# Means of two norms computed ahead of their rows, and a third slot for loads

**Profiler page.** One profiled execution on the slowest core, in us unless ns is written; L12 is line 12 of the kernel. 1 busy time (PEld: TensorE's weight loads), 2 busy tenths in 40 slices (PEclk: granted clock), 3 DMA queues, 4 the chain that ended last, 5 costly groups with the idle time before them and its releaser, 6 DMA issues.

```text
span 278.5 us, 3891 instructions; the slowest of 8 cores (275.6 to 278.5 us)
## 1 busy us (share of the span) xinstructions
PE 239.3 (86%) x1354; PEld 206.8 (74%) x1354; DVE 174.3 (63%) x528; ACT 136.4 (49%) x261; POOL 121.4 (44%) x75
## 2 busy tenths in 40 slices
PE   7899999999999999999999899910008699999995
PEld 6898999997989998988896666610008697766795
DVE  2787335634689684883544688888888833882221
ACT  4799555263287685785984350043325134623120
POOL 8207553367037343462441049866676509005000
PEclk9999999999999999999999999985557979999999
DMA  6995340009300000000499300335485407500001
GB/s 141 294 321 161 113 127 1 0 16 318 120 0 2 0 0 2 1 0 2 134 302 265 119 1 2 107 111 198 137 292 157 146 2 239 165 0 2 0 2 29
DMA packets 10203, 28.08 MB, mean 101 GB/s; under 512 B 1432, under 2 KB 4832, under 8 KB 9800
## 3 DMA queue, kind: packets, MB, share of 16 engines
q1 hardware_dynamic: 10184, 27.83, 32.3%
HBM read 27.62 MB, written 0.20 MB: 100 GB/s over the span
## 4 chain that ended last, share of the span: by engine, by line
PE 61%; POOL 11%; DMA 10%; DVE 6%; ACT 6%; SPq 3%; issue 2%; POOLq 0%; DVEq 0%; ACTq 0%
PE ps L140 11%; PE ps L142 10%; PE ps L141 10%; DMA t_raw<-in_wuT 5%; PE ps L1540 4%; PE ps L860 4%; POOL t_halves L1155 3%; POOL t_up_lo L1155 3%; PE ps L919 3%; PE ps L916 3%; PE ps L917 3%; DMA gates<-in_gates 3%; DMA t_raw<-in_ctxT 2%; PE ps L1506 2%; PE ps L1553 2%
## 5 line engine op out<-in xcount | busy, mean ns | idle before, releaser
L522 POOL TENSOR_TENSOR a_early<-a_p,a_early 128x400 fp32r<-128x400 f32 x29 | 33.3, 1149 | 46.9 <-ACT a_early L632 46.8
L701 DVE TENSOR_REDUCE a_maxima<-ps 100x1 f32<-100x384 f32 (+1 forms) x64 | 34.7, 556 | 10.5 <-PE ps L860 9.5
L279 PE MATMUL ps<-ident 128*128 128x128 f32 x104 | 15.4, 316 | 29.1 <-DVE t_col_factors L1351 27.5
L279 PEld LDWEIGHTS ps<-ident 128*128 128x128 f32 x104 | 14.7, 227 | 29.5 <-DVE t_col_factors L1351 27.6
L641 ACT ACTIVATE a_p<-ps 128x400 f32<-128x400 f32 (+1 forms) x52 | 26.2, 503 | 15.9 <-PE ps L142 15.4
L632 ACT ACTIVATE a_early<-a_p 128x400 fp32r<-128x400 f32 (+1 forms) x52 | 27.5, 531 | 0.0
L501 POOL TENSOR_TENSOR a_wq_lo<-a_raw,a_wq_hi 128x1536 fp32r<-128x1536 f32 x4 | 14.0, 3504 | 28.6 <-ACT a_wq_hi L593 28.6
L860 PE MATMUL ps<-a_k_hi,a_q_hi 96*100 96x384 f32 (+1 forms) x64 | 22.3, 350 | 0.6 <-DVE a_maxima L701 0.5
L685 DVE TENSOR_TENSOR a_k_lo<-ps,a_k_hi 96x384 fp32r<-96x384 f32 (+3 forms) x24 | 13.4, 559 | 12.4 <-ACT a_k_hi L558 12.1
L140 PE MATMUL ps<-a_wkv_hi,a_early 128*128 128x384 f32 (+2 forms) x58 | 20.2, 349 | 0.0
L722 DVE TENSOR_TENSOR a_early<-a_p,a_early 128x400 fp32r<-128x400 f32 (+1 forms) x23 | 13.6, 590 | 10.4 <-ACT a_early L632 10.1
(11 more groups left out here) (295 smaller groups left out, 650.2 us busy)
## 6 DMA issues: line engine op xcount, KB each, us to landing
a_raw<-in_wqT SPq DMA_DIRECT2D x4, 768.0 KB, 7.3
a_raw<-in_woT SPq DMA_DIRECT2D x1, 3072.0 KB, 12.5
t_raw<-in_ctxT SPq DMA_DIRECT2D x4, 722.0 KB, 8.3
t_raw<-in_wgT SPq DMA_DIRECT2D x4, 688.0 KB, 4.0
t_raw<-in_wuT SPq DMA_DIRECT2D x4, 688.0 KB, 4.2
t_rows<-in_ctx SPq DMA_DIRECT2D x1, 2048.0 KB
a_raw<-in_ctxT SPq DMA_DIRECT2D x8, 192.0 KB, 6.4
t_work<-in_wdT SPq DMA_DIRECT2D x1, 1536.0 KB, 9.0
```

Of the source, the lines that this page charges most:

```text
L279: pe.matmul(self.ps[:, bank, 0:128], self.ident[:, :], self.ident[:, :], start=True, stop=True)
L522: nc.gpsimd.tensor_tensor(low, of, high.bitcast(F32), ALU.subtract).then_inc(p_lo_ready, 1)
L701: nc.vector.tensor_reduce(maxima[:, i * G + g, c:c + 1], ps[0:T, turn_bank(use), 0:CHUNKS[c][1]], AX.X, ALU.max).then_inc(rough_max, 1)
```

**Old kernel.**

- median of 3 runs: 280.19 us
- the profiled execution, own time: 280.31 us
- its span on the slowest core: 278.5 us
- spans of the 8 cores: 275.6 to 278.5 us
- PE busy: 239.3 us (86%)
- DVE busy: 174.3 us (63%)
- ACT busy: 136.4 us (49%)
- POOL busy: 121.4 us (44%)
- chain that ended last: PE 61%, POOL 11%, DMA 10%, DVE 6%, ACT 6%

**Computes.**

```python
x = x + tanh(g_xattn[0]) * L0_xattn(layernorm(x), ctx, ...)   # 16 heads
x = x + tanh(g_ffn[0])   * L0_ffn(layernorm(x), ...)          # Sinkhorn, 4 streams of 128
x = x + tanh(g_xattn[1]) * L1_xattn(layernorm(x), ctx, ...)   # one head, width 512
x = x + tanh(g_ffn[1])   * L1_ffn(layernorm(x), ...)          # width 1376

# L0_ffn: H_res is a 4x4 matrix for each latent after 50 Sinkhorn steps, mixed with the identity
x_mixed = einsum('btij,btjc->btic', H_res, x_streams)
y_distributed = einsum('btc,btn->btnc', y, H_post)
return (x_mixed + y_distributed).reshape(B, T, nC)

# L1_xattn
scores = einsum('btd,bpd->btp', text @ Wq.T + bq, features @ Wk.T + bk) * scale
attended = einsum('btp,bpd->btd', softmax(scores), features)

# L1_ffn
h = silu(xf @ W_gate.T) * (xf @ W_up.T)
y = h @ W_down.T
```

**Modification.** A third load slot lies in the part of `rows` (the context rows used for weighing) that is loaded last; so only 5 tiles of rows are loaded early, the others after the twelfth piece, and GpSimd does its share of the mixing after the twelfth piece instead of the tenth. Each context row gets one more column that holds its sum over 512 numbers; ScalarE makes the sums of eight tiles and VectorE those of four, and the weighing product carries that column, so that its result holds 512 times the mean of the attended row. The mean of a mixed row is worked out by ScalarE from the sums of the streams and the 4x4 matrix. Each half of the rows is centred as soon as it is there. The variance and its reciprocal root follow later. The first gate and up block is reordered: it starts with the first half of the rows, and the second half is turned within it. Identity products stand one by one beside the mixing, and those ahead of the last norm's transposes are gone.

```diff
-STAGE_SLOTS = 2
-
-EARLY_ROWS = 8
+STAGE_SLOTS = 3
+
+EARLY_ROWS = 5
 DOWN_PIECE = PIECES.index(("down", 0))
 
-LATE_PIECE = DOWN_PIECE + STAGE_SLOTS
+STAGED_DOWN = 2
+LATE_PIECE = DOWN_PIECE + STAGED_DOWN
+SUMMED_BY_DVE = range(EARLY_ROWS, EARLY_ROWS + 4)
...
-WARM_START, WARM_LOOP, WARM_MIX, WARM_NORM, WARM_BETWEEN = 6, 22, 14, 6, 4
+WARM_START, WARM_LOOP, WARM_BETWEEN = 6, 22, 4
...
-        rows = s.context_rows = sb("rows", [128, NF, D])
-        raw = s.raw = sb("raw", [128, STAGE_SLOTS * CTX])
+
+        rows = s.context_rows = sb("rows", [128, NF, 1 + D])
+        raw = sb("raw", [128, 2 * CTX])
+
+        s.slots = [raw[:, 0:CTX], raw[:, CTX:2 * CTX], rows[:, :, :].rearrange("p f d -> p (f d)")[:, EARLY_ROWS * (1 + D):EARLY_ROWS * (1 + D) + CTX]]
...
+        def attended(bank, h):
+
+            return ps[0:T, bank, 1 - h:1 - h + HALF]
...
             for i in range(STAGE_SLOTS, LATE_PIECE):
-                if i == NK + 4:
+                sp.wait_ge(piece_lo, i - STAGE_SLOTS + 1)
+                s.stage(sp, i)
+                if i == LATE_PIECE - 1:
+                    sp.wait_ge(piece_lo, DOWN_PIECE)
                     full = CTX // 128
-                    sp.dma_start(rows[:, EARLY_ROWS:full, :], a["ctx"][EARLY_ROWS * 128:full * 128, :].rearrange("(f p) d -> p f d", p=128)).then_inc(s.rows_in, 16)
-                    sp.dma_start(rows[0:CTX - full * 128, full, :], a["ctx"][full * 128:CTX, :]).then_inc(s.rows_in, 16)
-                if i == DOWN_PIECE:
+                    sp.dma_start(rows[:, EARLY_ROWS:full, 1:], a["ctx"][EARLY_ROWS * 128:full * 128, :].rearrange("(f p) d -> p f d", p=128)).then_inc(s.rows_in, 16)
+                    sp.dma_start(rows[0:CTX - full * 128, full, 1:], a["ctx"][full * 128:CTX, :]).then_inc(s.rows_in, 16)
                     sp.wait_ge(f_done, NK)
...
-                if i == DOWN_PIECE - STAGE_SLOTS:
+                if i == DOWN_PIECE:
...
+            def sum_row(t):
+
+                n = FT[t][1]
+                tile = rows[0:n, t, 1:1 + D]
+                nc.scalar.activation(tile, tile, ACT.Copy, accum_out=rows[0:n, t, 0:1]).then_inc(row_sums_ready, 1)
+
+            for i in range(DOWN_PIECE):
                 high_piece(i)
-                if i > NK + 1:
+                if i >= DOWN_PIECE - EARLY_ROWS:
+                    act.wait_ge(s.early_rows_in, 16)
+                    sum_row(i - DOWN_PIECE + EARLY_ROWS)
+                if NK + 1 < i < 2 * NK + 2:
                     k = i - NK - 2
                     act.wait_ge(combine_done, k + 1)
                     nc.scalar.activation(combined[:, k, :], ps[:, COMBINE_BANKS[k], :], ACT.Copy).then_inc(combined_ready, 1)
+                if i == NK:
+                    act.wait_ge(base_chain, 9)
+                    for j in range(STREAMS):
+                        nc.scalar.activation(ps[0:T, BRANCH_BANK, j * SW:(j + 1) * SW], xn_streams[:, j, :], ACT.Copy,
+                                             accum_out=stream_sums[:, j:j + 1]).then_inc(streams_summed, 1)
+                    act.wait_ge(streams_summed, STREAMS)
+                    nc.scalar.activation(ps[0:T, BRANCH_BANK, :], s.x[:, :], ACT.Copy, accum_out=part_sums[:, STREAMS:]).then_inc(base_held, 1)
                 if i == 2 * NK + 1:
                     act.wait_ge(terms_done, 1)
                     nc.scalar.activation(bias_terms[:, :, :], ps[:, TERM_BANK, 0:2 * NK].rearrange("p (v k) -> p v k", k=NK),
                                          ACT.Copy).then_inc(terms_ready, 1)
 
-            act.wait_ge(base_chain, 8)
-            nc.scalar.activation(base_sum, x_streams[:, 0:STREAMS - 1, :], ACT.Copy).then_inc(base_held, 1)
-
-            s.estimate_root(act, s.mv[:, 1:2], s.eps[:, 0:1], s.var_ready, 3, 2)
+            act.wait_ge(sunk, 1)
+            for j in range(STREAMS):
+                nc.scalar.activation(parts[:, j * STREAMS:(j + 1) * STREAMS], sink[:, :, j], ACT.Identity, scale=stream_sums[:, j:j + 1],
+                                     accum_out=part_sums[:, j:j + 1]).then_inc(parts_summed, 1)
+            act.wait_ge(parts_summed, STREAMS)
+            act.wait_ge(base_held, 1)
+            nc.scalar.activation(parts[:, 0:STREAMS + 1], part_sums[:, :], ACT.Copy, scale=1.0 / D, accum_out=mixed_mean[:, :]).then_inc(mixed_mean_ready, 1)
             for h, bank in enumerate(MIXED_BANKS):
                 act.wait_ge(s.rows_turned, 3 + h)
                 nc.scalar.activation(xT[:, 2 * h:2 * h + 2, :], s.turned_half(bank), ACT.Copy).then_inc(s.xT_ready, 1)
+            s.estimate_root(act, s.mv[:, 1:2], s.eps[:, 0:1], s.var_ready, 3, 2)
...
-            for i in range(DOWN_PIECE - STAGE_SLOTS, DOWN_PIECE):
-                high_piece(i)
+            act.wait_ge(s.rows_in, 32)
+            for t in range(SUMMED_BY_DVE.stop, NF):
+                sum_row(t)
...
+            def centre_mixed(h, done):
+
+                half = slice(h * HALF, (h + 1) * HALF)
+                dve.wait_ge(mixed, done)
+                dve.wait_ge(mixed_mean_ready, 1)
+                dve.wait_ge(base_chain, 10)
+                nc.vector.tensor_scalar(s.xn[:, half], s.x[:, half], mixed_mean[:, :], None, ALU.subtract).then_inc(s.rows_ready, 1)
+
             count = 0
             for j in range(STREAMS):
                 for i in range(STREAMS - 1):
                     if j:
                         dve.wait_ge(mixed, count - STREAMS + 2)
                     to = x_streams if j == STREAMS - 1 else base_sum
+                    if (j, i) == (STREAMS - 1, 2):
+                        centre_mixed(0, count)
                     nc.vector.scalar_tensor_tensor(out=to[:, i, :], in0=xn_streams[:, j, :], scalar=sink[:, i, j:j + 1],
                                                    in1=base_sum[:, i, :], op0=ALU.mult, op1=ALU.add).then_inc(mixed, 1)
                     count += 1
-            dve.wait_ge(mixed, count)
             dve.wait_ge(pool_mixed, 1)
+            centre_mixed(1, count)
 
             s.count_halves()
-            s.centre_halves(dve, 2, 1)
+            s.aggregate(dve)
+            dve.wait_ge(s.var_ready, 3)
+            s.link(dve, nc.vector.tensor_scalar(s.var[:, :], s.mv[:, 1:2], LN_EPS, None, ALU.add))
+            s.refine_root(dve, s.rstd[:, :], s.var[:, :], s.root_ready, 4)
...
+            dve.wait_ge(s.rows_in, 32)
+            summed = slice(SUMMED_BY_DVE.start, SUMMED_BY_DVE.stop)
+            nc.vector.tensor_reduce(rows[:, summed, 0], rows[:, summed, 1:], AX.X, ALU.add).then_inc(row_sums_ready, 1)
...
+            s.count(nc.vector.tensor_scalar(mean_gain[:, :], gain[:, :], 1.0 / D, None, ALU.mult))
...
-                s.link(dve, nc.vector.scalar_tensor_tensor(out=half, in0=ps[0:T, bank, 0:HALF], scalar=gain[:, 0:1], in1=half, op0=ALU.mult, op1=ALU.add))
-            for h, bank in enumerate(WEIGHED[1][1]):
-                dve.wait_ge(weighed, h + 3)
-                s.add_half(dve, h, ps[0:T, bank, 0:HALF], gain[:, 1:2])
-
-            s.centre_halves(dve, 3, 2, ff_scale_ready)
-            for h, bank in enumerate(ATTENDED_BANKS):
+                s.count(nc.vector.scalar_tensor_tensor(out=half, in0=attended(bank, h), scalar=gain[:, 0:1], in1=half, op0=ALU.mult, op1=ALU.add))
+                if h == 0:
+                    dve.wait_ge(s.chain, s.links)
+                    s.link(dve, nc.vector.scalar_tensor_tensor(out=mean[:, :], in0=ps[0:T, bank, 0:1], scalar=mean_gain[:, 0:1], in1=s.mv[:, 0:1], op0=ALU.mult, op1=ALU.add))
+
+            def low_rows(h):
                 half = slice(2 * h, 2 * h + 2)
                 dve.wait_ge(x_hi_ready, h + 1)
-                nc.vector.tensor_tensor(x_lo[:, half, :], s.turned_half(bank), x_hi[:, half, :].bitcast(F32), ALU.subtract).then_inc(x_lo_ready, 1)
+                nc.vector.tensor_tensor(x_lo[:, half, :], s.turned_half(ATTENDED_BANKS[h]), x_hi[:, half, :].bitcast(F32), ALU.subtract).then_inc(x_lo_ready, 1)
+
+            for h, bank in enumerate(WEIGHED[1][1]):
+                half = slice(h * HALF, (h + 1) * HALF)
+                dve.wait_ge(weighed, h + 3)
+                dve.wait_ge(s.chain, s.links)
+                if h == 0:
+                    s.count(nc.vector.scalar_tensor_tensor(out=mean[:, :], in0=ps[0:T, bank, 0:1], scalar=mean_gain[:, 1:2], in1=mean[:, :], op0=ALU.mult, op1=ALU.add))
+                s.link(dve, nc.vector.scalar_tensor_tensor(out=s.x[:, half], in0=attended(bank, h), scalar=gain[:, 1:2], in1=s.x[:, half], op0=ALU.mult, op1=ALU.add))
+                nc.vector.tensor_scalar(s.xn[:, half], s.x[:, half], mean[:, :], None, ALU.subtract).then_inc(s.rows_ready, 1)
+                if h == 0:
+                    s.count(nc.vector.bn_stats(s.stats[:, 0, :], s.x[:, half]))
+            low_rows(0)
+            s.count(nc.vector.bn_stats(s.stats[:, 1, :], s.x[:, HALF:D]))
+            low_rows(1)
+            s.aggregate(dve)
+            dve.wait_ge(s.var_ready, 4)
```

(102 more changed lines are left out.)

**Forecast.** Two stretches were taken to matter: from the Sinkhorn loop's end to the score products, and the last norm. Gains of 2.1 + 0.4 + 1.9 = 4.4 us gave 275.8 us, range 273.9 to 278.2.

**Outcome.** The edit saved 0.9% of the run time.

The kernel after takes 277.92 us (median of 5 runs) against 280.19 us: a ratio of 0.991, 95% interval 0.9881 to 0.9938. That is 2.27 us faster. The profiled execution took 277.80 us, with a span of 275.7 us on core 7, the core that ended last; the span of before was 278.5 us on core 3.

A forecast was written before the change was run, and what follows sets the result against it.

The forecast's parts named there:

- GpSimd with a third slot: Before the mixing: GpSimd's pieces come close to its own 3.1 us instead of 4.4, freeing about 10 us for two more.
- The outcome that was feared: Loads keep the 4.4 us pace, twelve pieces end near 226.1 us, mixing 8.8 us late: about 284.6 us; chance of slower 0.07.
- Combined products near 220.6 us, 2.1 us gained: After the Sinkhorn loop: first half centred before VectorE's last mixing product, so combined products start near 220.6 instead of 222.72 us.
- The root "still without a wait" behind three quarters of the products: In the combined products: the reciprocal root moves behind three quarters of them, still without a wait.
- The clock, counted as 0.4 us: Combined products run at granted clock 0.61; nearer identity products may keep it up, for up to 1 us, 0.4 counted.
- The last norm, 1.9 us: Last norm: known mean lets the first half turn before the last weighing product; 2.54 us returned, less 0.5.
- The small charge for VectorE: Last norm: part of the 0.5 us taken off, shared with the second half's transposes, for two small mean operations on VectorE.
- Row sums beside the scores: Row sums, on ScalarE and in one VectorE reduction, fall beside the score products and cost nothing on the path.

**Why the prediction was right and where it was wrong.**

The kernel became 2.27 us faster, 280.19 to 277.92 us. The forecast was 4.4 us and 275.8 us: the direction and the range (273.9 to 278.2 us) held, the sum was twice too large. The main cause of the gain is in two parts. The new last norm, with its known mean, saves about 1.6 us on every core: with the last norm alone put back, the tail, the stretch from the 4x4 matrix at the end of the Sinkhorn loop to the last update, rose from 55.8 to 57.4 us on all eight cores. And extra losses that some cores had in the profiled execution before are gone: 1.62 us on three cores where TensorE's granted clock fell, 0.2 to 0.65 us on three where GpSimd was late. The early centring of the mixed rows, which was to bring 2.1 us, brings 0.13 us to a core without such a loss. The step that failed is the one that let the reciprocal root move behind three quarters of the combined products without a wait.

- **GpSimd with a third slot.** Forecast: close to its own 3.1 us for a piece, so that twelve pieces fit before the Sinkhorn loop ends. Right: on core 3 the last four pieces came 3.05 us apart and GpSimd then waited 5.68 us for the matrix, on all eight cores 3.2 to 5.7 us. With only the old mean of the mixed rows put back, and so with the third slot, the first combined product came 5.77 us after the matrix on all eight cores; before it was 5.95 to 6.42 us on the three late ones. The outcome that was feared, a pace of 4.4 us and 284.6 us in all, did not come.
- **Combined products near 220.6 us, 2.1 us gained.** They started at 220.41 us on the same core, 2.31 us earlier. But 0.43 us of that is a matrix that came sooner, and 0.65 us was GpSimd's lateness on that core; on a core without it the step is 1.23 us (5.77 to 4.54 us after the matrix).
- **The root "still without a wait" behind three quarters of the products.** Wrong, and this is the step that failed in the mechanism. At the spread itself TensorE did not wait: the root's diagonal was ready at 222.55 us and the product that spreads it came at 223.27 us (core 3). But copy, scaling, high part and low part follow the spread before the scores can start, and there TensorE waited 0.75 us. From the first combined product to the scores a core at full clock needed 4.89 us instead of 3.79 us, so that 1.10 of the 1.23 us were given back. With the spread one quarter sooner, and nothing else changed, the scores came 0.58 us earlier and the tail was 55.2 instead of 55.8 us on all eight cores. In that run about half of the remaining 0.51 us was a wait for the root itself at the spread (a step of 0.34 us where 0.11 is usual): with the early centring the root is ready 6.68 us after the matrix, against 5.99 us with the old mean put back.
- **The clock, counted as 0.4 us.** Mis-sized both ways: 1.62 us on three of eight cores, nothing on five. The direction was right. The row cited for it shows the clock of 0.61 alone; the little work is in the trace, where TensorE was busy for 0.57 of the 2.97 us ahead of the first combined product (core 3 before). Without the ten identity products beside the mixing the granted clock fell on all eight cores (to 0.50 on core 5), and the kernel took 280.22 us, against 280.93 us for the kernel before beside it; with them but with the old centring it fell on two. With both it fell on none of the eight. So what TensorE does in this gap counts. The Trainium skill, "TensorE: Matmul & The Clock Gate", section "Part 1: The HAM clock gate", says: "the default state is throttled, and activity releases the throttle." The traces here agree: without the identity products core 5 had 0.50 after a stretch in which TensorE was busy for 0.32 of 3.70 us, and 1.00 again from 226.5 us on, after 3.30 us in which it was busy throughout.
- **The last norm, 1.9 us.** Close to right: from the first score product to the first gate product it took 21.65 us instead of 23.52 us, 1.87 us less. The small charge for VectorE showed as a 0.40 us wait of TensorE in the weighing. One reading behind it was wrong: VectorE was said to work without a gap before the last update, but there it waits 0.81 us for TensorE, before and after; it is ahead of the first half's update that it has no gap. From the gate products to the end it took 0.22 us more, where the second half's transposes now stand, which leaves 1.65 us.
- **Row sums beside the scores.** Right: from the first score product to the first transposes of the probabilities it took 7.88 us after and 7.90 us before (core 3).
- **From one core to the kernel.** This is, beside the wait for the root, why the sum was twice too large. All terms were read from the core that ended last before, and that core's tail did shrink by 4.05 us, near the 4.4 us. That nearness is luck: the combined products gave 0.78 us there (0.65 and 0.13) where 2.1 were counted, the clock 1.62 where 0.4 were, the last norm 1.65 where 1.9 were. And the kernel's time is that of the slowest of eight cores. Before, the slowest was one that had lost time to both the clock and GpSimd; such a core had 4.05 us to gain, one without either loss 1.78 us. After, all tails are equal, and the core that ends last is the one that comes last to the matrix: in the profiled executions the deciding core's tail fell from 59.83 to 55.76 us, but that core wrote its matrix at 217.58 us, where the deciding core of before did at 216.30 us. That is -4.07 + 1.28 = -2.79 us from last update to last update in these two executions; the medians differ by 2.27 us. Why cores arrive at different times was not tried.

**What to carry to other kernels.**

When a kernel's time is that of its slowest core, read each term of the sum on several cores before adding: a loss seen on the core that ends last may be that core's alone, and it is then worth no more than the distance to the next core. When work is moved off the path, follow what depended on it up to the next product: here a root that came later and was spread two quarters of the combined products further back took back most of a gain of 1.23 us. Where TensorE has a gap ahead of short products, shortening the gap and filling it are worth measuring apart from the work that was saved.

**What was not expected of the hardware.**

Two cores of the same execution with the same spacing of work can get different clocks. Before, cores 2 and 4 both started the combined products 5.77 to 5.78 us after the matrix, and core 2 needed 5.42 us to the scores at a mean granted clock of 0.69, core 4 3.79 us at 1.00. What tells such cores apart was not tried. The Trainium skill, "TensorE: Matmul & The Clock Gate", section "Part 1: The HAM clock gate", tells of a point of change that varies from run to run. The traces here agree in so far as the same spacing of work gave 5.42 us on one core and 3.79 us on another.

Ten small products that nothing needs were worth more than the whole early centring. Without them the granted clock stayed at 0.50 through most of the combined products: on core 5 the stretch from the first of them to the scores took 7.47 us instead of 4.89 us, and the kernel kept almost nothing of its gain (ratio to the kernel before 0.998 instead of 0.991).
